# First attention: GpSimd makes the bf16 parts of the row maxima, from two buffers

**Profile.** One profiled execution on the slowest core, in us unless ns is written; L12 is line 12 of the kernel. 1 busy time (PEld: TensorE's weight loads), 2 busy tenths in 40 slices (PEclk: granted clock), 3 DMA queues, 4 the chain that ended last, 5 costly groups with the idle time before them and its releaser, 6 DMA issues. The chain is left out here.

```text
span 2732.8 us, 57456 instructions
## 1 busy us (share of the span) xinstructions
PE 2351.0 (86%) x21056; PEld 1566.4 (57%) x21056; DVE 1998.3 (73%) x4979; ACT 1441.3 (53%) x2409; POOL 1665.6 (61%) x2072
## 2 busy tenths in 40 slices
PE   1655688888888888799999999959979999999996
PEld 0523444444444446466666666649966666666664
DVE  8868878888888883776665666537756887878875
ACT  3435556566565654345555555437745555555553
POOL 4578614343424332358888888745527888888886
PEclk6767779999999987899999999979989999999998
DMA  2040032323223223011111111223311222222222
GB/s 64 1 181 26 11 102 78 107 82 103 94 91 103 82 67 113 9 32 48 44 53 51 44 50 51 75 66 103 103 53 45 63 72 64 63 69 63 69 54 66
DMA packets 200065, 185.31 MB, mean 68 GB/s; under 512 B 36538, under 2 KB 163579, under 8 KB 199772
## 3 DMA queue, kind: packets, MB, share of 16 engines
q1 hardware_dynamic: 191594, 164.85, 20.6%
q0 software_dynamic: 8192, 16.79, 2.1%
HBM read 105.52 MB, written 69.58 MB: 64 GB/s over the span
## 5 line engine op out<-in xcount | busy, mean ns | idle before, releaser
L1994 DVE CUSTOM_DVE_ANT_0 a_scored<-a_pMax,a_causal 128x128 bf16<-128x128 f32 (+3 forms) x1024 | 450.1, 486 | 335.5 <-PE a_pMax L2212 328.7
L1903 ACT ACTIVATE a_PT<-a_pST 128x1024 f32<-128x1024 f32 (+1 forms) x384 | 338.6, 882 | 319.6 <-PE a_pST L2202 309.1
L1216 DVE TENSOR_REDUCE a_max<-a_pair_banks 128x2 f32<-128x1024 f32 (+3 forms) x512 | 404.6, 821 | 94.4 <-PE a_pair_banks L826 87.2
L1141 ACT ACTIVATE a_PT<-a_pair_banks 128x1024 f32<-128x1024 f32 (+1 forms) x384 | 334.4, 886 | 249.6 <-PE a_pair_banks L826 247.8
L1821 POOL TENSOR_SCALAR_AFFINE_SELECT a_PT<-a_PT 128x256 f32<-128x256 f32 x512 | 211.9, 425 | 213.3 <-ACT a_PT L1903 186.5
L2220 PE MATMUL a_pO<-a_PT,a_V 128*64 128x512 f32 (+3 forms) x2048 | 308.4, 444 | 14.3 <-POOL a_PT L1821 14.3
L1839 POOL TENSOR_TENSOR a_SM<-a_PT 128x768 f32<-128x768 f32 x128 | 234.7, 1834 | 10.7
L2220 PEld LDWEIGHTS a_pO<-a_PT,a_V 128*64 128x64 f32 x2048 | 137.0, 138 | 171.4 <-issue 122.1
L1843 POOL TENSOR_TENSOR a_SM<-a_SM,a_PT 128x512 f32<-128x512 f32 x128 | 211.9, 1655 | 10.6
L2195 PE MATMUL a_pST<-a_q_high,a_k_high 64*128 64x512 f32 (+3 forms) x1024 | 199.9, 387 | 9.6 <-ACT a_PT L1903 8.3
L1068 POOL TENSOR_TENSOR a_half_less<-a_mv,a_fixed 128x4 f32<-128x4 f32 x30 | 6.0, 200 | 311.8 <-DVE a_y L1258 311.8
(11 more groups left out here) (369 smaller groups left out, 6505.8 us busy)
## 6 DMA issues: line engine op xcount, KB each, us to landing
a_rden<-inverse_sums_dram SPq DMA_DIRECT2D x128, 256.0 KB, 4.0
a_KS<-k_parts_dram SPq DMA_DIRECT2D x60, 224.0 KB
a_QS<-q_parts_dram SPq DMA_DIRECT2D x64, 192.0 KB
m_x<-x_sorted_dram SPq DMA_DIRECT2D x71, 128.0 KB, 2.3
y_sorted_dram<-m_y SPq DMA_DIRECT2D x71, 128.0 KB, 1.8
x_sorted_dram<-ffn_zeros SPq DMA_DIRECT2D x17, 512.0 KB, 5.1
q_parts_dram<-a_parts SPq DMA_DIRECT2D x16, 384.0 KB, 2.7
k_parts_dram<-a_parts SPq DMA_DIRECT2D x16, 384.0 KB
```

Source lines behind the costliest of these rows:

```text
L1141: a.activation(PT[p][:, :, at:at + w], score_bank[k][:, :, 0:w], ACT.Exp, scale=SCALE).then_inc(exped.sem, 1)
L1216: last = v.tensor_reduce(MX[:, :, p, j], max_bank[m][:, :, at:at + (j + 1) * P], AX.X, ALU.max, negate=True)
L1903: a.activation(PT[s.q % 2][:, :, k * TOK:k * TOK + w], pST[:, :, 0:w], ACT.Exp, scale=SCALE).then_inc(exped.sem, 1)
L1994: last = v.tensor_tensor_reduce(scored[:, cc, at:at + w], pMax[:, cc, at:at + w], causal[:, TOK - w:], -1.0, 3e38, ALU.add, ALU.min, MX[pa ...
```

**Old kernel.**

- median of 3 runs: 2720.61 us (2709.93 to 2732.2)
- the profiled execution's own time: 2734.79 us
- its span: 2732.8 us, 57456 instructions
- TensorE matmul busy: 2351.0 us (86%)
- VectorE busy: 1998.3 us (73%)
- GpSimd busy: 1665.6 us (61%)
- ScalarE busy: 1441.3 us (53%)
- stretch 560 to 760 us (first attention): PE 174.47, DVE 171.28, ACT 118.21, POOL 79.82 us of 200; PE clock 0.92

**Computes.**

```python
Q, K, V = relu(x @ Wq + bq), relu(x @ Wk + bk), relu(x @ Wv + bv)
scores = einsum('bqhd,bkhd->bhqk', Qh, Kh) / sqrt(dh)
scores = where(key_mask == 0 or not tril, NEG, scores)
attn = softmax(scores, axis=-1) * query_mask
out = einsum('bhqk,bkhd->bqhd', attn, Vh) + x
s = layernorm(out) * gamma + beta
x = x + s * g          # g: the gate, from the first feed-forward
```

**Modification.**

`m_split` moves from VectorE's program to GpSimd's, with the same four operations. On GpSimd it stands once ahead of the loop, and in each unit behind the residual (where there is one) and ahead of the split of k. MX becomes two buffers, taken in turn by the unit's number; the first maxima of a unit wait until the parts of the unit two before are made. The four numbers of steps per turn are adjusted.

```diff
-    PER_D, FIRST_LESS_D, PER_G, FIRST_LESS_G = 54, 13, 72, 30
+    PER_D, FIRST_LESS_D, PER_G, FIRST_LESS_G = 38, 13, 88, 30
...
-        MX = sb("max", [P, 2, PAIRS, TB])
+        MX = [sb(f"max{i}", [P, 2, PAIRS, TB]) for i in range(2)]
...
         @block.gpsimd
+            def m_split(step, u):
+                maxed.wait(g, NM * (PAIRS * u + PAIRS) - 1)
+                m_turned.wait(g, u - 1)
+                m = MX[u % 2][:].rearrange("p c k j -> p c (k j)")
+                step.then(g.tensor_copy(mp[:, :, 0], m))
+                step.then(g.tensor_tensor(mrest[:], m, mp[:, :, 0], ALU.subtract))
+                step.then(g.tensor_copy(mp[:, :, 1], mrest[:]))
+                step.then(g.tensor_tensor(mp[:, :, 2], mrest[:], mp[:, :, 1], ALU.subtract))
+                g.sem_inc(m_parts.sem, 1)
...
             split(step, 1, 1, k_in, k_parts)
+            m_split(step, 0)
...
                     if n.odd and not n.no_before:
                         residual(step, n.b - 1, 1 - n.parity)
+                    if not n.end:
+                        m_split(step, n.u + 1)
                     if n.prepare:
                         split(step, n.b + 2, 1, k_in, k_parts)
...
         @block.vector
             def maxima(u, p, m):
                 n = NM * (PAIRS * u + p) + m
+                if m == 0:
+                    m_parts.wait(v, u - 2)
                 max_ready.wait(v, n)
                 for j, at in MAXB[m]:
-                    last = v.tensor_reduce(MX[:, :, p, j], ...)
+                    last = v.tensor_reduce(MX[u % 2][:, :, p, j], ...)
...
-            def m_split(step, u):
-                ... the same four operations, on v
...
-            m_split(step, 0)
...
                     lead(1, 2)
-                    if not n.end:
-                        m_split(step, u + 1)
                     lead(2, 0)
```

More of the change, by code:

```diff
@@ L1213, in maxima @@
                 n = NM * (PAIRS * u + p) + m
+                if m == 0:
+                    m_parts.wait(v, u - 2)
                 max_ready.wait(v, n)
                 for j, at in MAXB[m]:
-                    last = v.tensor_reduce(MX[:, :, p, j], max_bank[m][:, :, at:at + (j + 1) * P], AX.X, ALU.max, negate=True)
+                    last = v.tensor_reduce(MX[u % 2][:, :, p, j], max_bank[m][:, :, at:at + (j + 1) * P], AX.X, ALU.max, negate=True)
                 last.then_inc(maxed.sem, 1)
-            def m_split(step, u):
[L1220 to L1227, removed]
             def o_normal(step, n, b, group, g, parity):
```

**Effect.** The kernel now needs 0.61% more time.

| | before | after |
|---|---|---|
| median of 8 runs each | 2725.22 us (2709.93 to 2734.65) | 2741.10 us (2732.57 to 2749.57) |
| ratio, 95% interval | | 1.0061 (1.0043 to 1.0080): 16 us slower |
| the profiled execution's own time | 2734.79 us | 2745.11 us |
| its span | 2732.8 us | 2743.1 us |
| TensorE matmul busy | 2351.0 us | 2344.9 us |

What follows compares the result with a forecast made beforehand. In the first attention (some 680 us) TensorE and VectorE were taken to bound each other; odd-unit waits less small savings gave plus 0.7 us a pair, about plus 10 us, so 2731 us, range 2705 to 2756 us.

Steps and rivals of the forecast that it cites:

- GpSimd takes 1.4 us for the parts: First attention, each unit: four operations on GpSimd at about 0.26 us each, with gaps 1.4 us.
- they are there 2.2 us after TensorE used to turn them: Odd units: parts made behind the residual are ready at 742.4, TensorE turned them at 740.2, so it waits 2.2 us more.
- even units don't mind: Even units: harmless, since the maxima are ready at 714.6 and TensorE turns the parts only at 718.6.
- about 1.5 us a pair come back: Per pair: 0.94 us from a later maximum's wait, some 0.3 us in the even unit, 0.3 us in the odd one's rest.
- plus 0.7 us a pair in about 15 odd units: First attention: net plus 1.3 us per odd unit less the small savings, plus 0.7 us a pair, about plus 10 us.
- The rival: VectorE's 1.7 us per unit: half of 54 us comes through, odd wait costs 15, near 2705 us; faster by over 1%: 0.10.
- the relief: VectorE in the first attention: some 1.7 us less per unit, 54 us over 32 units, the most that could be had.

**Why the prediction was right, and which terms its sum lacked.**

The main cause of the measured outcome: in 13 of the 16 odd units GpSimd makes the parts of the maxima only behind the split of q and the four-operation residual, and TensorE, which takes its work in order, stands idle for 3.45 to 3.64 us until they come, where it waited 1.11 us before. A pair of units falls into two halves: the first reaches from TensorE's turning of the parts in an even unit to that in the odd unit and ends with this wait, the second from there to the next even unit's. Over 13 pairs TensorE's idle time in the first half rose from 3.69 to 6.18 us, and in the second it fell from 1.97 to 0.76 us. The kernel went from 2725.22 to 2741.10 us, ratio 1.0061 (1.0043 to 1.0080). Three runs carry this. With the parts given back to VectorE in the odd units alone the ratio was 0.9986 (0.9965 to 1.0007), so the loss is in the odd units. With one 1.27 us operation of the residual left out, the changed kernel fell by about 13 us and the wait from 3.64 to 2.12 us, while the kernel before fell by 5 us with its waits unchanged. With the two buffers alone and the parts still on VectorE, the ratio was 1.0000 (0.9975 to 1.0024). What the split of q alone adds was not tried. In the last odd unit that makes parts, GpSimd has no split of q; TensorE turned the parts there without a wait, though that unit lacks other work too.

Point by point:

- Predicted: GpSimd takes 1.4 us for the parts, they are there 2.2 us after TensorE used to turn them, and even units don't mind. Measured: 1.36 us from the end of the residual to that of the parts, and from the even unit's turning to the odd one's 24.13 us in place of 21.57, plus 2.6 us (2.2 to 2.4 us in most pairs). In even units TensorE turns the parts without a wait. Right.
- Predicted: about 1.5 us a pair come back, 0.94 of it from a wait for a maximum. Measured: the second half shrank by 1.98 us. Only 1.2 us of that are idle time saved; the other 0.8 us are the same matmuls at a higher granted clock (0.890 against 0.855). The sum had no term for the clock, and the runs don't show that the change raised it: in four kernels with the odd units' parts on VectorE the clock of this half was 0.855 to 0.924.
- Predicted: plus 0.7 us a pair in about 15 odd units. Measured: 44.22 to 44.80 us, plus 0.58 us a pair, some 7.5 us over the 13 odd units in which TensorE waits. That 0.58 is so near to 0.7 is in part luck, as the profile of the kernel before has the low clock. TensorE's idle time alone rose by 1.3 us a pair (5.66 to 6.94). Against the kernel with the two buffers alone, whose clock in the second half was 0.883, the pair grew by 0.80 us, some 10 us over 13 pairs.
- Predicted: 2731 us, plus 10 us over the kernel before; measured 16 us by the medians, and 10.3 us between the two profiled executions. Those 10.3 us are made up so: 1.6 us ahead of the loop, where TensorE waits 6.16 us for the first parts (5.17 before); minus 3.4 us in the first three units, which have no residual (67.1 to 63.7 us); plus 7.7 us in the rest of the loop; plus 4.8 us behind it; minus 0.3 us in all that follows. The first two terms were missing from the forecast. The first is not shown to come from the change: TensorE first turned parts at 341.9 to 344.4 us in the five profiles with GpSimd making them there, and at 342.6 to 343.2 us in the three with VectorE. The 4.8 us lie between the first router matmul and the second attention, a stretch that took 28.8 to 35.9 us in the eight profiles of this study with no order by the change: 31.1 and 28.8 us in two kernels with the parts on VectorE, 35.8 in another. It is not an effect of the change that these runs show. The remaining 6 us between the profiled pair and the medians go with the executions that were profiled: that of the kernel before took 2734.79 us, 9.6 us over its median, that of the changed kernel 2745.11 us, 4.0 us over its own.
- The rival, that VectorE's relief of 1.7 us a unit would be worth more than the wait: true where nothing stands in front of the parts on GpSimd (the first three units took 63.7 to 65.3 us in the four kernels with all parts on GpSimd, 66.3 to 67.1 us in the three with all on VectorE), untrue in the odd units behind. And the relief was smaller than reckoned: 43.5 us in all, not 54.

What made VectorE's four operations dear was that in odd units they ran beside GpSimd's split of q and residual: a subtraction of 0.19 us took up to 1.27 us, which is one GpSimd operation. Timeline of the kernel before, an even and an odd unit:

```profile
626.71 0.19 DVE L1226 TENSOR_TENSOR a_mparts<-a_mrest,a_mparts 128x32 bf16<-128x32 f32 x1
...
735.76 1.27 POOL L1060 TENSOR_TENSOR a_att<-a_att,a_rows 128x512 f32<-128x512 f32 x1 [0.24 <-POOL a_parts L1052]
735.82 1.27 DVE L1226 TENSOR_TENSOR a_mparts<-a_mrest,a_mparts 128x32 bf16<-128x32 f32 x1
```

The trace agrees with the Trainium skill, page "GPSIMD Engine Reference", section "Key points": GpSimd shares its memory interfaces with VectorE, with contention for VectorE's instructions that read two inputs from on-chip memory or run in a two-port mode. In the kernel with the odd units back on VectorE the same fate met a cast (1.26 us for 0.18). The change takes these four operations out of GpSimd's way, 54.5 us of busy time in the kernel before, but others came into it. Between 330 and 1045 us the addition behind the aggregated statistics rose from 252 to 410 ns in the mean (7.5 to 11.9 us), the seed of the Newton iteration from 160 to 281 ns, and the normalisation from 16.6 to 21.3 us in all. So only 43.5 us left VectorE.

Putting the parts ahead of the residual was no remedy: the wait for the parts went, but VectorE then waited 3.44 us for the residual ahead of its statistics and TensorE 3.42 us for the maximum behind them, and the ratio was 1.0102 (1.0068 to 1.0137). With the statistics moved later as well it stayed at 1.0102 (1.0046 to 1.0157); TensorE then stood 3.04 us in the next even unit, by the order of the program for the keys that the last piece of GpSimd's chain feeds. In the odd units GpSimd has about 12.8 us of work in one row, with a reader waiting at several points of it; the 1.4 us more lengthened a pair in each of the three orders that were tried, by 0.6, 1.4 and 1.1 us. That it is the keys that are waited for in the last one is argued from the program's order and not shown.

**What to carry to other kernels.**

An engine that is busy 44% of a stage (GpSimd with the change, 141 of the 320 us from 560 to 880 us) may still have no room where the new work would stand: look at when its queue reaches that point, against the time at which the reader asks, in each kind of unit apart. Where work in a row has several readers, a new order can move the wait to another reader, as it did here in the two orders tried beside the first. And check a saving by halves of the period between two fixed marks, where a gain and a loss that nearly cancel in the total stand apart.

**What the runs showed of the hardware.**

VectorE's single-input casts, too, are held while GpSimd works on large tiles: 0.18 us alone, up to 1.27 us beside the residual. The four small operations that make the parts kept their length on GpSimd in all 32 units: the casts took 209 to 210 ns, the subtractions 243 to 247 ns.

The granted clock of TensorE moved the time by as much as the change did. In the second half of a pair, the length in one and the same kernel went with it: in the kernel before with the shorter residual it was 21.0 to 21.5 us where the clock was 0.92, and 22.2 to 22.8 us where it was 0.85. Behind the loop the clock fell from 2.4 to 1.2 GHz while TensorE's rows were busy without a gap. The view by windows of the kernel before (length, then busy us of TensorE's matmuls and weight loads, VectorE, ScalarE and GpSimd, the granted clock as a share of 2.4 GHz, DMA share, GB/s):

```profile
1050.00:1055.00 5.00, 5.00 (x49) 5.00 (x48) 3.98 (x24) 2.21 (x5) 0.48 (x1) 1.00 0.50 186
1055.00:1060.00 5.00, 5.00 (x34) 5.00 (x34) 0.09 (x1) 1.64 (x3) 4.59 (x4) 0.69 0.58 213
1060.00:1065.00 5.00, 5.00 (x27) 5.00 (x26) 4.07 (x24) 1.17 (x2) 0.00 (x0) 0.50 0.28 107
```

There TensorE turns one batch after another and multiplies each with the router's weights. From the drop on such a step took 2.45 us in place of 1.28 us, and how many of them fell behind the drop (7 steps in the profile before, 11 in that after) made the 4.8 us of difference in that stretch. What brought the clock down there was not tried.
